# Three-layer graph attention on one core: the rows and the adjacency of the next batch loaded at other points of the pass, and the instruction orders of TensorE, VectorE and ScalarE written anew

## The chip, the core and the metric

The kernel runs on one core of a Trainium2 chip. TensorE (PE) does matrix products and transposes, VectorE (DVE) and ScalarE (ACT) empty its PSUM banks and do element-wise work, GpSimd (POOL) does small element-wise work, and SyncE (SP) issues nearly all DMAs. The metric is device time in microseconds. The kernel before took 1572.73 us (median of three runs, 1570.03 to 1574.24). All engines run their own instruction stream in order and meet only at semaphores.

## The reference, cut to what matters

```python
# x: (16, 512, 256), adj: (16, 512, 512), float32; 8 heads of 32
def graph_attention(x, bias, W, a_src, a_dst):          # used twice
    h = einsum('bnd,dhk->bhnk', x, W)
    s, t = h . a_src, h . a_dst                         # one number per row and head
    e = leaky_relu(s[..., :, None] + t[..., None, :], 0.2) + bias
    return softmax(e) @ h
attn = graph_attention(layer_norm(x), adj, W1, 8 heads) + x
x    = graph_attention(layer_norm(attn), adj, W2, 1 head) + attn
# last layer: scores Q K^T / sqrt(32) + gate bias + log(adj + 1e-9)
out  = softmax(scores + (x.w_g[:D])[:, None] + (x.w_g[D:])[None, :] + b_g + log(adj + 1e-9)) @ V + x
```

The 16 batches are independent of each other.

## The kernel before, in words

The two graph-attention layers ("A") of one batch run beside the last layer ("B") of the batch before. A first stretch does batch 0's A work and starts batch 1's. Then a loop of 14 passes (`Fori(0, B - 2)`, function `pair` on each engine) follows: a pass with number i does the biased attention of batch b = i, the second layer of batch a = i + 1, and the first layer of batch n = i + 2. `final` does what is left for batches 14 and 15, and `last` the biased attention of batch 15.

In a pass the biased attention has 32 units. Unit u is a `score` on PE (L1724), an addition of the logarithm of the adjacency with a row maximum on DVE (`unit`, L1279), an exponential on ACT (`exp`, L783), four transposes on PE (`turn`, L1732) and a copy out of PSUM on ACT (`keep`, L796). Four PSUM banks (`ring_b`) serve all of them in the fixed order of the list `Bb`; `ring_a` with two banks serves the A work in the order of the list `A`. A bank is refilled only when its last reader is done, so these lists and the order of calls in `pair` for PE, DVE and ACT have to agree. They are all written out by hand.

The A work of a pass, in order: `a_back` (L1668) turns the heads of layer one of batch a; DVE's `first_layer_rows` divides them (L1231, L1235) into `x2`; POOL adds `x_rows` (L630, `x2_ready`); DVE's `layer_norm(a, 1)` and `normalise(a, 1)` follow (L1137, L1156); PE turns them (`a_features`, L1556), multiplies by the attention vectors (`source_and_target`, L1576); DVE takes `target_maximum`, ACT makes `factor_rows` (L706 to L712) and `factor_columns`; `values_2` (L1604) and `second_layer` (L1681) end layer two. In between, for batch n, DVE does `layer_norm(n, 0)` and `normalise(n, 0)` on `x_rows`, and `adjacency_maxima` on `adj_rows`; ACT does `exp_adjacency` (L687), PE turns the result, ACT copies it out (`exp_adjacency_turned`, L697). The second half of a pass holds the eight heads of layer one of n (`g`, `weights`, `group`: L1624, L1210, L1648), the queries and keys, and at the end `b_back`, which turns the result of B.

SP's order in a pass (`round_of`): `keep_x3` (L534), `load_adj` (L488, 1 MB) after the exponentials of the previous adjacency are made, `load_x` (L484, 0.5 MB) after `x2_ready`, then the first half of the query and key strips (L497, L518), `load_log_adj(0)` (L492), the second half of the strips, `load_log_adj(1)` and `store` (L538). ACT's `adjacency_logarithm` (L741) turns each half of `log_adj` into its logarithm; half 1 has to have landed. ScalarE switches tables (ACT_TABLE_LOAD) between exponential and logarithm.

Of the kernel before, what the change touches and what calls it, by code (L numbers as in the profile page):

```python
# [110 lines left out]
def two_gat_layers_then_biased_attention(  # L111
# [34 lines left out]
    with ExitStack() as ctx:  # L146
# [196 lines left out]
        def emptied(name):  # L343
# [12 lines left out]
            + of(1, cols_fill(0) + exp_t_fills + value_1_fills(0)) + of(1, value_1_fills(1) + g_fills(0))  # L356
# [11 lines left out]
            a_back_fills(0, 1) + a_back_fills(2, 3) + a_feature_fills(1) + st_fill(1) + cols_fill(1)  # L368
            + value_2_fills(0) + g2_fill + value_2_fills(1),
# [5 lines left out]
            score_fills(*range(0, 4)) + turned_fills(0) + score_fills(4) + value_3_fills(0) + turned_fills(1, 2)  # L375
            + score_fills(5) + turned_fills(3, 4) + score_fills(6) + value_3_fills(1) + score_fills(7, 8)
            + turned_fills(5, 6) + score_fills(9) + turned_fills(7) + score_fills(*range(10, 13))
            + turned_fills(8, 9) + score_fills(13, 14) + turned_fills(10) + score_fills(15) + turned_fills(11)
            + score_fills(16) + turned_fills(12, 13) + score_fills(17) + turned_fills(14, 15) + feature_fills
            + score_fills(18) + turned_fills(16) + score_fills(19, 20) + q_fills + score_fills(21)  # L380
            + turned_fills(17, 18) + gate_fill + score_fills(22) + turned_fills(*range(19, 22)) + k_fills
            + score_fills(*range(23, 26)) + turned_fills(22) + score_fills(26) + turned_fills(23)
            + score_fills(27) + turned_fills(24, 25) + score_fills(*range(28, 31)) + turned_fills(26)
            + score_fills(31) + turned_fills(*range(27, 32)) + back_fills,
            4, counted("b_filled"), emptied("b"))
        BF = Banks(
            score_fills(*range(0, 4)) + value_3_fills(0) + turned_fills(0) + score_fills(4) + value_3_fills(1)
            + score_fills(5) + turned_fills(*range(1, 4)) + score_fills(6, 7) + turned_fills(4, 5)
            + score_fills(8, 9) + turned_fills(*range(6, 9)) + score_fills(10, 11) + turned_fills(9)
            + score_fills(12, 13) + turned_and_score_fills(range(10, 16), 4) + turned_fills(16) + feature_fills  # L390
            + turned_fills(17) + score_fills(20) + turned_fills(18) + score_fills(21) + turned_fills(19)
            + score_fills(22, 23) + q_fills + turned_fills(20) + score_fills(24) + gate_fill
            + turned_fills(21, 22) + score_fills(25) + k_fills + score_fills(26, 27)
            + turned_and_score_fills(range(23, 26), 5) + turned_fills(26, 27) + score_fills(31)
            + turned_fills(*range(28, 32)) + back_fills,
            4, counted("final_b_filled"), emptied("final_b"), used_once=True, follows=(Bb, Batch(B - 3)))
        BL = Banks(
            score_fills(*range(0, 5)) + turned_fills(0, 1) + score_fills(5, 6) + turned_fills(*range(2, 6))
            + value_3_fills(0) + value_3_fills(1) + score_fills(*range(7, 10)) + turned_fills(6)
            + score_fills(10, 11) + turned_fills(7) + score_fills(12) + turned_fills(8) + score_fills(13)  # L400
# [67 lines left out]
        def _(sp):  # L468
# [1707 lines left out]
```

## Time and profile before

| | us |
|---|---|
| median of the three runs | 1572.73 |
| the profiled execution's own time | 1570.03 |
| its span | 1568.2 |
| one pass, store to store, mean of 13 | 93.26 |
| PE busy in one such pass (mean) | 87.59 |
| DVE, ACT, POOL busy in one such pass (mean) | 65.94, 72.43, 13.48 |
| end of the last pass to the end of the span | 122.6 |

The 14 passes are over 80% of the time, and all look alike, so one pass is read closely, the one between the stores at 886.43 and 979.60 us. A line "A <- B" in a view of waits says that A sat idle until B released it.

### The profile page before, as it was taken

How to read it: one execution, taken by the hardware profiler on the slowest of the kernel's cores; microseconds unless marked ns; L12 is line 12 of the kernel's file. 1: busy time of each engine (PE TensorE's matmuls, PEld its weight loads, DVE VectorE, ACT ScalarE, POOL GpSimd, SP SyncE). 2: the span in 40 equal slices, each digit the busy share in tenths (PEclk: the TensorE clock that was granted, in tenths of full speed). 3: DMA queues.
4: the chain of work that ended last, by engine and by line, in shares of the span. 5: the costliest groups of instructions: out<-in, count | busy, mean ns of one | idle time of the engine just before them, and what ended most of it. 6: DMA issues, size and time to landing. Idle time of an engine off the chain costs nothing.

```text
span 1568.2 us, 32776 instructions
## 1 busy us (share of the span) xinstructions
PE 1423.6 (91%) x9680; PEld 891.6 (57%) x9680; DVE 1066.4 (68%) x3190; ACT 1158.0 (74%) x2336; POOL 218.2 (14%) x192
## 2 busy tenths in 40 slices
PE   4787998999999898999989999898999989899886
PEld 2343756556574665656556565655657466565654
DVE  5855666776667767666876766677666776766544
ACT  2326778787877878787787877878787787877897
POOL 1002020110201111020111101011020111102020
PEclk9999999999999999999999999999999999999999
DMA  6005041230504214040330504124050321404050
GB/s 159 14 1 136 8 112 59 62 113 20 155 0 98 78 42 133 20 128 27 75 101 21 155 0 109 67 54 121 20 155 0 93 83 38 138 20 116 1 136 14
DMA packets 64468, 113.06 MB, mean 72 GB/s; under 512 B 14871, under 2 KB 33175, under 8 KB 64439
## 3 DMA queue, kind: packets, MB, share of 16 engines
q1 hardware_dynamic: 63334, 112.17, 26.3%
q10 hardware_dynamic: 1104, 0.53, 0.2%
q8 instruction: 15, 0.25, 0.1%
q14 instruction: 15, 0.11, 0.0%
HBM read 44.44 MB, written 8.39 MB: 34 GB/s over the span
## 4 chain that ended last, share of the span: by engine, by line
issue 70%; PE 11%; POOL 10%; ACT 4%; DVE 3%; DMA 1%; POOLq 1%; SPq 0%; ACTq 0%; DVEq 0%
POOL x L630 2%; POOL q_lo L608 2%; POOL rstd L601 2%; PE heads_a L1648 1%; ACT logits L783 1%; POOL qk_f L639 1%; PE ring_a L1604 1%; DVE probs_a L1210 1%; PE ring_b L1702 1%; PE ring_b L1732 1%; POOL k_lo L608 1%; POOL ac_parts L616 1%; ACT turned L796 1%; PE ring_a L1576 1%; PE heads_b L1750 1%
## 5 line engine op out<-in xcount | busy, mean ns | idle before, releaser
L783 ACT ACTIVATE logits<-logits,row_max 128x512 f32<-128x512 f32 x512 | 366.2, 719 | 69.6 <-DVE row_max L1279 67.2
L1279 DVE CUSTOM_DVE_ANT_0 logits<-ring_b,log_adj 128x512 f32<-128x512 f32 x512 | 344.2, 688 | 106.6 <-issue 75.3
L796 ACT ACTIVATE turned<-ring_b 128x512 f32<-128x512 f32 x512 | 289.7, 594 | 130.2 <-PE ring_b L1732 129.3
L1210 DVE SCALAR_TENSOR_TENSOR probs_a<-ring_a,fc_cols,exp_adj_t 128x512 f32<-128x512 f32 x480 | 327.0, 744 | 13.7 <-PE ring_a L1624 13.7
L1732 PE MATMUL ring_b<-ident,logits 128*128 128x128 f32 x2048 | 293.7, 276 | 16.2 <-ACT logits L783 11.3
L1732 PEld LDWEIGHTS ring_b<-ident,logits 128*128 128x128 f32 x2048 | 239.0, 141 | 93.5 <-issue 25.3
L1648 PE MATMUL heads_a<-probs_a,v 128*32 128x512 f32 x1024 | 247.1, 603 | 3.4 <-ACT heads L736 1.7
L1648 PE MATMUL heads_a<-probs_a,fc_cols 128*32 128x512 f32 x1024 | 247.0, 602 | 0.0
L1724 PE MATMUL ring_b<-k_stack,q_stack 100*128 100x512 f32 x512 | 232.9, 484 | 3.2 <-ACT turned L796 2.2
L608 POOL TENSOR_TENSOR q_lo<-qk_f,q_hi 128x512 fp32r<-128x512 f32 x32 | 41.1, 1285 | 639.3 <-ACT q_hi L766 639.3
L1648 PEld LDWEIGHTS heads_a<-probs_a,v 128*32 128x32 f32 x1024 | 52.7, 109 | 128.7 <-issue 87.7
L1750 PE MATMUL heads_b<-turned,v 128*32 128x256 f32 x2048 | 122.7, 380 | 1.8 <-ACT turned L796 1.8
L1724 PEld LDWEIGHTS ring_b<-k_stack,q_stack 100*128 100x128 f32 x512 | 92.9, 191 | 46.0 <-issue 19.7
L1681 PE MATMUL heads_a<-v,probs_a 128*128 128x258 f32 x480 | 114.7, 381 | 0.1
L1750 PEld LDWEIGHTS heads_b<-turned,v 128*32 128x32 f32 x2048 | 64.1, 110 | 73.0 <-issue 33.3
L1604 PE MATMUL ring_b<-wv,feat_b 128*128 128x256 f32 x256 | 66.5, 405 | 39.4 <-DVE row_max L1279 39.4
L783 ACT ACTIVATION_READ_ACCUMULATOR logits<-logits,row_max 128x1 f32 x512 | 99.7, 195 | 0.0
L1681 PEld LDWEIGHTS heads_a<-v,probs_a 128*128 128x128 f32 x480 | 87.7, 190 | 11.1 <-DVE x L1259 0.3
L639 POOL TENSOR_TENSOR qk_f<-qk_f,x_kept 128x512 f32<-128x512 f32 x32 | 40.2, 1276 | 352.2 <-DVE qk_f L1216 352.2
L1257 DVE RECIPROCAL recip<-heads_a 128x1 f32<-128x1 f32 x60 | 10.1, 169 | 108.2 <-PE heads_a L1681 107.8
L1604 PEld LDWEIGHTS ring_b<-wv,feat_b 128*128 128x128 f32 x256 | 48.0, 196 | 61.8 <-DVE row_max L1279 56.1
L1216 DVE TENSOR_TENSOR qk_f<-ring_b,recip_b 128x512 f32<-128x512 f32 x32 | 20.6, 686 | 83.8 <-PE ring_b L1659 83.8
(128 smaller groups left out, 2131.3 us busy)
## 6 DMA issues: line engine op xcount, KB each, us to landing
adj_rows<-in_adj_dram SPq DMA_DIRECT2D x16, 1024.0 KB, 6.1
log_adj<-in_adj_dram SPq DMA_DIRECT2D x32, 512.0 KB, 3.4
q_stack<-q_hi SPq DMA_DIRECT2D x128, 128.0 KB, 2.3
k_stack<-k_hi SPq DMA_DIRECT2D x128, 128.0 KB, 2.4
x_rows<-in_x_dram SPq DMA_DIRECT2D x16, 512.0 KB, 6.7
q_stack<-q_lo SPq DMA_DIRECT2D x64, 128.0 KB, 2.4
k_stack<-k_lo SPq DMA_DIRECT2D x64, 128.0 KB, 2.4
x_kept<-x SPq DMA_DIRECT2D x16, 512.0 KB, 3.5
```

The lines of the kernel that those rows point to most:

```text
L608: ins = pool.tensor_tensor(low[:, m, :], qk_f32[:, m, :], high[:, m, :].bitcast(F32), ALU.subtract)
L639: pool.tensor_tensor(out_rows[:, rows, :], out_rows[:, rows, :], x3_kept[:, rows, :], ALU.add).then_inc(out_ready, 1)
L783: nc.scalar.activation(tile, tile, ACT.Exp, bias=row_max[:, it, h:h + 1], scale=-1.0, accum_out=row_sum[:, it, h:h + 1]).then_inc(probs_b_ ...
L796: nc.scalar.activation(turned[:, n % TURNED, :, t * P:(t + 1) * P], bank_b(ring, ("turned", u)).rearrange("p (j i) -> p j i", i=P), ACT.Co ...
L1210: nc.vector.scalar_tensor_tensor(probs_a[:, (p + 1) % 2, k, jt, :], bank_a(ring, ("g", h)), fc_cols[:, 0, jt, 32 + h:33 + h], turned_exp[: ...
L1279: nc.vector.tensor_tensor_reduce(logits[:, u % LOG_BUFS, :], bank_b(ring, ("score", u)), log_adj[:, it, :], -1.0, FAR, ALU.add, ALU.min, r ...
L1604: mm = nc.tensor.matmul(as_rows(bank)[:, t, :], features[:, k, it * P:(it + 1) * P], w[:, k, :], start=(k == 0), stop=(k == KT - 1))
L1648: mm = nc.tensor.matmul(heads_a[c:c + DH, :], stationary, probs_a[:, (p + 1) % 2, k, jt, :], start=(jt == 0), stop=(jt == IT - 1), tile_po ...
L1681: mm = nc.tensor.matmul(heads[:, 0:D + 2], probs[:, jt, it * P:(it + 1) * P], v2[:, jt, :], start=(jt == 0), stop=(jt == IT - 1))
L1724: nc.tensor.matmul(bank_b(ring, ("score", u)), q_stack[0:STACK, h, it * P:(it + 1) * P], k_stack[0:STACK, h, :], start=True, stop=True).th ...
L1732: mm = nc.tensor.transpose(bank_b(ring, ("turned", u))[:, jt * P:(jt + 1) * P], logits[:, u % LOG_BUFS, jt * P:(jt + 1) * P], ident[:])
L1750: mm = nc.tensor.matmul(heads_b[32 * g:32 * g + 32, tiles[0] * P:(tiles[1] + 1) * P], v3[:, jt, h * DH:(h + 1) * DH], turned[:, (4 * hf + ...
```

## The change

On SP, `load_x` stands at the very start of the round, right behind the store of the round before and ahead of `keep_x3`. `load_adj` no longer stands there: the adjacency of the batch after n is loaded in the middle of the round, behind `load_log_adj(0)` and its wait. The first such load is issued ahead of the loop, and one round is taken out of the loop because it has nothing left to load. The orders of calls on PE, DVE and ACT, and the bank lists, are new in `first`, `pair`, `final` and `last`. No instruction of PE, DVE or POOL is added or removed.

```diff
+            sp.wait_ge(exp_adj_ready, Batch(1).count(IT, IT))
+            load_adj(2)
+
-            def round_of(ring, n, a, b, into, following, source):
-
+            def round_of(ring, n, a, b, into, following, x_source, adj_source):
+
+                if n is not None:
+                    load_x(a, x_source)
                 keep_x3(b)
-                if n is not None:
-                    sp.wait_ge(exp_adj_ready, a.count(IT, IT))
-                    load_adj(source)
-                    load_x(a, source)
                 ring.wait_filled(sp, b, ("score", NU // 2 - 1))
                 queries(ring, b, a, 0)
                 gate_terms(a, 0)
                 keys(a, 0)
                 ring.wait_emptied(sp, b, ("score", 3 * NU // 4 - 1))
                 load_log_adj(0, following)
+                if adj_source is not None:
+                    sp.wait_ge(exp_adj_ready, n.count(IT, IT))
+                    load_adj(adj_source)
                 ring.wait_filled(sp, b, ("score", NU - 1))
...
-            with sp.Fori(0, B - 2) as i:
-                round_of(Bb, Batch(i, 2), Batch(i, 1), Batch(i), i, i + 1, i + 2)
-            round_of(BF, None, Batch(B - 1), Batch(B - 2), B - 2, B - 1, None)
+            with sp.Fori(0, B - 3) as i:
+                round_of(Bb, Batch(i, 2), Batch(i, 1), Batch(i), i, i + 1, i + 2, i + 3)
+            round_of(Bb, Batch(B - 1), Batch(B - 2), Batch(B - 3), B - 3, B - 2, B - 1, None)
+            round_of(BF, None, Batch(B - 1), Batch(B - 2), B - 2, B - 1, None, None)
```

ScalarE, start of `pair`:

```diff
+                adjacency_logarithm(b, 1)
                 exp(0)
-                adjacency_logarithm(b, 1)
                 exp(1)
                 keep(0)
+                keep(1)
                 exp(2)
                 exp(3)
-                keep(1)
                 keep(2)
+                keep(3)
                 exp(4)
                 a_features(A, a, 1)
-                keep(3)
                 exp(5)
+                exp(6)
                 keep(4)
                 factor_rows(A, a, a, 1)
-                exp(6)
                 a_features(A, a, 0)
```

VectorE, start of `pair`:

```diff
+                first_layer_rows(A, a, (0,))
                 unit(0)
-                first_layer_rows(A, a, (0,))
                 unit(1)
                 first_layer_rows(A, a, (1,))
...
                 normalise(a, 1)
+                unit(5)
+                unit(6)
                 layer_norm(n, 0)
-                unit(5)
                 target_maximum(A, a, a, 1)
-                unit(6)
+                unit(7)
                 normalise(n, 0, b)
-                g_low_part(a, 1)
-                values_3(Bb, b, 1)
-                unit(7)
                 adjacency_maxima(n, 0)
                 unit(8)
+                values_3(Bb, b, 1)
```

TensorE, start of `pair`:

```diff
+                a_back(A, a, (0, 1))
                 score(0)
-                a_back(A, a, (0, 1))
                 score(1)
                 a_back(A, a, (2, 3))
                 score(2)
                 score(3)
                 turn(0)
+                turn(1)
                 score(4)
                 values_3(Bb, b, 0)
-                turn(1)
                 turn(2)
+                turn(3)
                 score(5)
-                turn(3)
+                score(6)
+                score(7)
                 a_features(A, a, a, 1)
                 turn(4)
-                score(6)
+                score(8)
                 source_and_target(A, a, 1)
                 values_3(Bb, b, 1)
-                score(7)
-                score(8)
                 turn(5)
                 a_features(A, a, n, 0)
-                turn(6)
-                factor_columns(A, a, 1)
                 score(9)
+                factor_columns(A, a, 1)
+                turn(6)
                 values_2(A, a, (0,))
```

In `first`, `exp_adjacency` of batch 1 and one `adjacency_logarithm` stand earlier; in `final`, ACT's `exp(0)` now stands ahead of `adjacency_logarithm(b, 1)`. The rest of the new orders moves scores, turns, exponentials and copies by one to three places.

## Rows read from the trace of the kernel before

**Rows 1.** Windows from store to store: three passes and the sum of 13; columns in the header.

```profile
core 0: us, PE busy (x) PEld busy (x) DVE busy (x) ACT busy (x) POOL busy (x), PEclk, DMA share, GB/s
606.42:700.04 93.62, 88.47 (x608) 56.55 (x606) 65.92 (x201) 72.51 (x147) 13.47 (x12) 0.98 0.27 74
886.43:979.60 93.17, 87.41 (x609) 55.32 (x607) 65.94 (x201) 72.52 (x147) 13.50 (x12) 1.00 0.27 74
sum 1212.34, PE 1138.69 PEld 721.63 DVE 857.20 ACT 941.56 POOL 175.24; mean PE 87.59 PEld 55.51 DVE 65.94 ACT 72.43 POOL 13.48
```

**Rows 2.** The four longest waits of PE in the pass from 886.43 to 979.60: total us, times, longest.

```profile
PE ring_b L1604 <- DVE row_max L1279: 2.4, 2, 1.8
PE ring_a L1556 <- ACT exp_adj_t L697: 1.0, 1, 1.0
PE ring_a L1668 <- DVE x L1235: 0.9, 1, 0.9
PE ring_b L1732 <- ACT logits L783: 0.8, 2, 0.5
```

**Rows 3.** Timeline of PE in that pass: start, length, what, idle before it.

```profile
894.99 1.93 PE L1576 MATMUL ring_a<-feat_a,wa 128*64 128x512 f32 x4
898.77 1.99 PE L1604 MATMUL ring_b<-wv,feat_b 128*128 128x256 f32 x8 [1.85 <-DVE row_max L1279]
900.41 0.82 PE L1724 MATMUL ring_b<-k_stack,q_stack 100*128 100x512 f32 x2
905.14 1.93 PE L1604 MATMUL ring_a<-w,feat_a 128*128 128x256 f32 x8
```

**Rows 4.** Timeline of DVE at the same place.

```profile
892.19 1.37 DVE L1156 TENSOR_SCALAR heads<-x,mean_var,rstd 128x256 f32<-128x256 f32 x4
895.90 1.41 DVE L1137 BATCH_NORM_STATS2 stats<-x_rows 128x6 f32<-128x256 f32 x4 [2.33 <-DMA x_rows<-in_x_dram]
898.01 0.69 DVE L1279 CUSTOM_DVE_ANT_0 logits<-ring_b,log_adj 128x512 f32<-128x512 f32 x1
907.43 2.73 DVE L1249 SCALAR_TENSOR_TENSOR probs_a<-ring_a,fc_cols,exp_adj_t 128x512 f32<-128x512 f32 x4 [0.41 <-PE ring_a L1630]
```

**Rows 5.** Timeline of SP's DMA issues at the end and start of a pass.

```profile
881.22 0.39 SPq L492 DMA_DIRECT2D log_adj<-in_adj_dram  x1
888.39 0.38 SPq L488 DMA_DIRECT2D adj_rows<-in_adj_dram  x1
889.22 0.60 SPq L484 DMA_DIRECT2D x_rows<-in_x_dram  x1
```

**Rows 6.** Tile view of x_rows: landing time of its loads, issue to landing.

```profile
DMA to landing us min/median/max: 3.7/6.7/6.9
```

**Rows 7.** Timeline of ACT across the start of the same pass.

```profile
884.91 0.72 ACT L783 ACTIVATE logits<-logits,row_max 128x512 f32<-128x512 f32 x1 [0.60 <-DVE row_max L1279]
885.74 1.28 ACT L741 ACT_TABLE_LOAD   x1
889.50 0.72 ACT L783 ACTIVATE logits<-logits,row_max 128x512 f32<-128x512 f32 x1
```

**Rows 8.** Timeline of ACT at the start of the final stretch, where the logarithm comes first.

```profile
1444.02 1.15 ACT L741 ACTIVATE log_adj<-log_adj,eps 128x1024 f32<-128x1024 f32 x1 [1.83 <-DMA log_adj<-in_adj_dram]
1445.19 1.28 ACT L783 ACT_TABLE_LOAD   x1
```

**Rows 9.** Page, the part on DMA issues: KB each, median us to landing.

```profile
adj_rows<-in_adj_dram SPq DMA_DIRECT2D x16, 1024.0 KB, 6.1
```

**Rows 10.** Windows inside a pass: a stretch of lowered clock, the loads at a pass's start, the second strips.

```profile
616.00:622.50 6.50, 4.39 (x14) 2.76 (x13) 6.09 (x25) 3.44 (x7) 1.01 (x1) 0.81 0.00 0
609.00:616.00 7.00, 6.40 (x36) 4.22 (x35) 4.43 (x18) 6.78 (x15) 1.06 (x2) 1.00 0.87 291
959.90:974.80 14.90, 14.90 (x161) 7.24 (x163) 10.29 (x25) 12.22 (x25) 0.00 (x0) 1.00 0.61 148
```

**Rows 11.** Waits of PE in the first stretch, 0 to 140 us: the longest.

```profile
PE ring_a L1556 <- DVE qk_f L1156: 14.8, 1, 14.8
```

More of the change, by code:

```diff
@@ L872, in pair @@
                 exp(9)
-                values_2(A, a, (1,))
                 keep(8)
                 exp(10)
+                exp(11)
+                values_2(A, a, (1,))
                 factor_rows(A, a, n, 0)
@@ L941, in keep @@
                     keep_turned(BF, b, u)
+                exp(0)
                 adjacency_logarithm(b, 1)
-                exp(0)
                 exp(1)
                 keep(0)
+                exp(2)
                 keep(1)
-                exp(2)
                 exp(3)
+                keep(2)
                 a_features(AL, a, 1)
-                keep(2)
                 exp(4)
@@ L956, in final @@
                 exp(6)
+                factor_columns(AL, a, 1)
                 keep(4)
-                factor_columns(AL, a, 1)
                 exp(7)
+                exp(8)
                 keep(5)
-                exp(8)
                 values_2(AL, a, (0,))
@@ L1008, in final @@
                 exp(28)
+                keep(26)
                 exp(29)
                 exp(30)
-                keep(26)
                 keep(27)
+                exp(31)
                 keep(28)
-                exp(31)
                 keep(29)
@@ L1031, in last @@
                 keep(0)
+                keep(1)
                 exp(3)
                 exp(4)
-                keep(1)
                 keep(2)
@@ L1053, in last @@
                 keep(10)
+                exp(14)
                 keep(11)
-                exp(14)
+                exp(15)
                 keep(12)
-                exp(15)
                 keep(13)
+                exp(16)
                 keep(14)
-                exp(16)
+                exp(17)
                 keep(15)
-                exp(17)
                 keep(16)
                 exp(18)
+                keep(17)
                 exp(19)
-                keep(17)
+                exp(20)
                 keep(18)
-                exp(20)
                 exp(21)
@@ L1460, in final @@
                 unit(1)
+                first_layer_rows(AL, a, (1,))
                 unit(2)
-                first_layer_rows(AL, a, (1,))
+                layer_norm(a, 1)
+                values_3(BF, b, 0)
                 unit(3)
-                values_3(BF, b, 0)
-                layer_norm(a, 1)
+                normalise(a, 1)
                 unit(4)
-                values_3(BF, b, 1)
-                normalise(a, 1)
                 unit(5)
@@ L1472, in final @@
                 unit(7)
+                values_3(BF, b, 1)
                 unit(8)
+                g_low_part(a, 1)
                 weights_of_c_2(AL, a)
-                g_low_part(a, 1)
                 unit(9)
@@ L1913, in pair @@
                 score(18)
+                turn(15)
+                score(19)
                 g(0)
                 turn(16)
-                score(19)
+                turn(17)
                 g(1)
@@ L1920, in pair @@
                 g(2)
+                numerators(Bb, b, 1)
                 group(0, 0)
                 group(0, 1)
-                numerators(Bb, b, 1)
-                g(3)
-                score(21)
-                turn(17)
-                turn(18)
+                turn(18)
+                turn(19)
+                score(21)
+                turn(20)
+                g(3)
+                g(4)
+                score(22)
                 gates(Bb, b)
@@ L1952, in pair @@
                 score(29)
+                g(6)
                 group(1, 3)
```

381 lines of the change are left out of this document (189 added, 192 removed).

## The prediction

> **What bounds the kernel now.** I read the windows from store to store first, because 14 passes of the same work make up most of the span. In [rows 1] a pass is 93.2 us and PE is busy for 87.4 of them; ACT has 72.5, DVE 65.9 and POOL 13.5. So PE bounds the pass, and a change of order can give back no more than PE's gaps, 93.26 - 87.59 = 5.7 us, and a little inside the busy time. Next I read PE's waits for one pass [rows 2]: the four longest groups are 5.1 us together. Their places come from the timelines. Three of them lie in the first 20 us of the pass; the 1.0 us behind `exp_adj_t` lies later, where two banks carry four turned tiles. From there to the end of the pass PE has no idle entry.
>
> The costliest gap has a plain cause. In [rows 3] PE ends `source_and_target` at about 896.9 and starts `values_3(1)` at 898.77, after 1.85 us idle put down to DVE's row maximum. In [rows 4] DVE finished `normalise(a, 1)` at 893.56 and then stood 2.33 us for `x_rows`. Unit 5 is queued behind that wait, so its maximum comes at 898.7 and not before 895; ACT's `exp(5)`, `turn(5)` and the bank of `values_3(1)` wait for it. The view of SP's issues [rows 5] says why the rows are late: they are issued at 889.22 behind 1 MB of adjacency issued at 888.39. Their median landing is 6.7 us, the shortest of all 3.7 [rows 6].
>
> **What the change does to the x load.** It cannot be issued much earlier: it waits for `x2_ready`, POOL's second addition, which ends within 0.2 us of the present issue. What goes is the megabyte ahead of it. With only the store of 886.43 before it I take 3.7 us plus a little for sharing with `keep_x3`, now issued behind it: landing at about 893.2, bounds 892.9 (3.7 us) and 895.9 (6.7 us, as now). On DVE, `layer_norm(n, 0)` now stands behind units 5 and 6. Each is 0.61 us from start to start, so DVE reaches it at 893.56 + 1.2 = 894.8. The wait of 2.33 us goes; at the late bound 1.1 us of it stays. What is late next is the chain a-heads, `x2`, `layer_norm(a, 1)`, `normalise(a, 1)`, which ends at the same 893.56 as now.
>
> **The logarithm moved ahead of `exp(0)`.** Now ACT switches to the exponential, does `exp(0)` at 884.91, switches back at 885.74, takes the logarithm, switches a third time and does `exp(1)` at 889.50 [rows 7]. Afterwards the logarithm follows the one at the end of the pass before, with only copies between. Two switches of 1.28 us leave ACT, 2.57 us a pass. They do not leave PE's path, because ACT has 20 us to spare. The price is that `exp(0)` now waits for `log_adj` half 1. The start of the final stretch already has this order [rows 8]: the logarithm waits 1.83 us for its DMA and starts at 1444.02, the switch back at 1445.19, so `exp(0)` at 1446.5. The store of that pass is issued at 1445.64, 886.43 + 559.21 as the passes go; placed beside the store at 886.43 that is `exp(0)` at 887.3, 2.4 us later than now. `exp(1)` comes at 888.1, 1.4 us earlier than now. PE has nothing left ahead of `turn(0)` after 886.9, since `values_3(0)` stands behind it: I expect 1.2 us idle before `turn(0)` and 0.5 before `turn(1)`, where 0.57 (the shorter of the two waits of L1604) and 0.5 (L1732) of [rows 2] go. This 0.6 us more lies beside the feature chain on DVE and does not reach `source_and_target`, which I put at 895.2 (now 894.99), as scores 7 and 8 also stand ahead of it.
>
> The Trainium skill ("ScalarE: Activation LUTs", section Table sets: the hidden batching unit) says that exponential and logarithm share one set, so that going from one to the other costs no second load. The trace differs: a load of 1.28 us stands between them in [rows 7] and [rows 8]. The same page (section What ACT_TABLE_LOAD costs) gives a switch about 2.66 us with a drain; here a load takes 1.28 us and what is behind it starts at once. By the page's set rule the two removed switches would save nothing on ACT, by its drain 5.3 us; the sum for PE stays the same, since ACT is not its limit.
>
> **From `source_and_target` to `values_2`, on PE.** Now it is 905.14 - 896.9 = 8.2 us [rows 3]. After the change the same stretch holds `values_3(1)` 1.64 (898.77 to 900.41, [rows 3]), and by their spacing in that timeline four short pieces of about 0.4 (`turn(5)`, `turn(6)`, `factor_columns(1)`, `score(9)`) and `a_features(n, 0)` of 0.9: 4.1 us of work. One wait stays: DVE does `layer_norm(n, 0)` 894.8 to 896.9, `target_maximum` to 898.1, unit 7, then `normalise(n, 0)` 898.7 to 900.1, and PE's `a_features(n, 0)` follows that, 0.7 us idle. ACT's `factor_rows`, started by the target maximum, ends at 900.8, in time. So the stretch is 4.8 us, 3.4 less; minus the 0.2 of the later start, `values_2(0)` begins 3.2 us earlier.
>
> **Does the rest of the pass keep it?** DVE's `weights_2` moves from 907.4 to about 904.2, which is 3.2 as well. `exp_adjacency` on ACT depends on the last adjacency maximum and `factor_rows(n, 0)`, which come at about 911.7 and 913.7; it then starts some 2.7 us earlier than now. I therefore take 2.7 us a pass. The second half is dense on PE; its new order can cost or gain. For it and for all that I can't place I allow from 1.0 us gained (the whole gap of `exp_adj_t` in [rows 2]) to 1.9 lost (a new wait as long as the longest of the pass, 1.85).
>
> **The adjacency in the middle.** It is issued behind `load_log_adj(0)`, at about 24 us before the end of the pass, and its data is wanted 20 us into the next one: cost nothing there. It now shares the engines with the second half of the strips. That window moves 148 GB/s over 14.9 us [rows 10]; 1.05 MB more makes 218 GB/s, and 291 GB/s has been moved at a pass's start [rows 10]. The strips are wanted by unit 16 of the next pass only. The one consumer that is near is `log_adj` half 1, issued at 881.22 [rows 5] and, after the change, on the path of `exp(0)`. No row shows it behind a megabyte: from 0 to 6.1 us [rows 9]. I take 0, because between the adjacency and it SP issues 10 us of strips and the megabyte is gone by then. `keep_x3` has a whole pass to land.
>
> **Clock.** Two of the 13 passes (one is the 93.62 of [rows 1]) show a granted clock of 0.81 right behind the gap before `values_3(1)` [rows 10], a part of it at 1.2 GHz after PE had idled 2.1 us. Without that gap I count 0.3 us for each, 0.6 in all. The loop without its last round costs nothing: the same SP instructions stand behind the loop.
>
> **The ends.** The longest gap at the start, 14.8 us [rows 11], is the very first load and stays. Smaller ones can be moved a little by `exp_adjacency` standing earlier; in `final`, `exp(0)` first adds two switches. I take -1 us, from -5 to +3.
>
> **Sum.** Against the execution of 1570.03 us: 14 x 2.7 = 37.8, 0.6 for the clock, 1 for the ends, 39.4 off: 1530.6. The median of the runs is 2.7 us above that execution, so 1533.3, say 1534. Bounds: 14 x (3.2 + 1.0) + 0.6 + 5 = 64 off, 1508; and 14 x (2.7 - 1.9) - 3 = 8 off, 1565.
>
> **Rivals.**
> (A) As worked out, 1.8 to 3.6 us a pass: 1520 to 1547. Chance 0.56.
> (B) The gain is mostly given back. DVE's wait was only the last of several; with units 7 and 8 no longer between, PE waits for `normalise(n, 0)` and for `turn(0)`, and the dense half gets a gap of its own. For it: the chain to 893.56 is untouched, and PE's waits in [rows 2] have four different releasers. Against it: the wait of DVE is at the head of a queue that ACT and PE both wait for. 0.3 to 1.8 us a pass: 1547 to 1568. Chance 0.17. Within 0.3% (4.7 us, about what runs of this kernel can tell from no change): 0.08 more.
> (C) More than forecast: the gap at `exp_adj_t` and that before the second `a_back` (0.9) go too, 3.7 to 4.5 us a pass: 1505 to 1520. Speaks for it: the head rows of `a_back` are now divided ahead of unit 0. Against: two banks still carry four tiles. Chance 0.11.
> (D) Slower. `log_adj` half 1 lands late because the megabyte is in front of the strips, and since the logarithm now stands first on ACT, every exponential and copy is queued behind it. `turn(0)` slips with it, then unit 4 on DVE, then `normalise(a, 1)`. DVE reaches unit 4 at 891.0 and `turn(0)` is done at 888.5, so the first 2.5 us cost nothing; from there each us costs a us. It passes the 2.7 gained at 5.2 us of lateness; at the full 6.1 a pass loses 0.9 us, and if the dense half adds a wait of 1 us, 1.9: 1585 to 1600. Chance 0.08.
>
> **Numbers.** The likeliest is 1534. Range 1512 to 1562: it leaves out D, most of the no-change case, the edge of B and of C. Faster by over 0.3%: 0.84; within: 0.08; slower: 0.08.
>
> **What would show it.** Right: no wait of DVE for `x_rows` in the loop; `x_rows` lands in under 5 us; one logarithm switch and one exponential switch a pass, ACT busy near 70 us; store to store 90.5 us with PE busy still 87. Wrong: a pass above 92 us; ACT waiting for `log_adj` by more than 3 us; PE gaps of over 1 us in the second half; a landing of `x_rows` that DVE still waits for.

## The result and the profile after

The changed kernel takes 1550.35 us, median of 4 runs (1548.98 to 1550.63); the kernel before, timed beside it, takes 1573.34 (1570.03 to 1574.24). The ratio is 0.9852, 95% interval 0.984 to 0.9865: 23 us faster, about 0.6 of the gain that was forecast (1534), inside the range.

The profiled execution took 1550.27 us. The first lines of its page:

```profile
span 1548.5 us, 32727 instructions
...
PE 1438.7 (93%) x9680; PEld 907.2 (59%) x9680; DVE 1066.8 (69%) x3190; ACT 1128.0 (73%) x2310; POOL 217.7 (14%) x192
```

PE is busy for 93% of the span, so there is still little to gain but in its gaps and in its clock.

The windows from store to store answer to [rows 1]: two passes, a stretch inside the second, and the sum of 13 passes (us, then busy us and instructions of each engine, granted clock, DMA share, GB/s):

```profile
878.52:968.43 89.91, 86.98 (x606) 55.39 (x605) 65.93 (x199) 69.87 (x144) 13.45 (x12) 1.00 0.28 77
968.43:1060.19 91.76, 88.53 (x606) 56.66 (x605) 65.88 (x199) 70.30 (x146) 13.45 (x12) 0.98 0.28 75
970.70:976.00 5.30, 5.24 (x23) 4.40 (x24) 2.85 (x14) 3.17 (x8) 1.05 (x2) 0.68 0.61 211
...
sum 1189.26, PE 1146.41 PEld 731.96 DVE 856.29 ACT 914.35 POOL 174.41; mean PE 88.19 PEld 56.30 DVE 65.87 ACT 70.33 POOL 13.42
```

Thirteen passes went from 1212.34 to 1189.26 us, 93.26 to 91.48 each: 23.1 us less. The stretch up to the first store of the output became 2.6 us longer (233.30 before, 235.94 after), and the tail behind the last store of the loop 0.7 longer (119.23 up to the store of the last batch, now 119.92). That is the span, 19.7 us less.

The passes are of two kinds. Three have a granted clock of 1.00 and take 90.33, 89.91 and 90.03 us, 90.09 on average: 3.2 less than before. Ten are at 0.96 to 0.98 and average 91.90: 1.4 less. One of the ten is the first, 93.42 us at 0.96, with a longer gap of its own; the other nine average 91.73. Before, two of 13 were below 1.00. The stretch 970.70 to 976.00 shows what the 0.98 stands for: 5.3 us at 0.68, a part of it at 1.2 GHz. PE's busy time rose by 0.6 us a pass, from 87.59 to 88.19, though it does the same work; in the three passes at 1.00 it is 86.98.

What the x load was to do, it does. The tile view of `x_rows` (what DVE idled for, and the landing times) beside [rows 6], and DVE's wait in the stretch from 140 to 170 us:

```profile
  DMA x_rows<-in_x_dram: 9.2, 2
...
DMA to landing us min/median/max: 3.5/3.7/7.2
```

```profile
DVE stats L1145 <- DMA x_rows<-in_x_dram: 5.2, 1, 5.2
```

The median landing is 3.7 us instead of 6.7. Two waits are left in the whole run: the very first load, and one of 5.2 us in pass 0, the pass ahead of the first store. SP's issues show why that one stays, and what `log_adj` looks like in the loop (start, length, line, what):

```profile
144.60 0.60 SPq L491 DMA_DIRECT2D adj_rows<-in_adj_dram  x1
145.59 0.41 SPq L487 DMA_DIRECT2D x_rows<-in_x_dram  x1
...
955.53 1.55 SPq L500 DMA_DIRECT2D q_stack<-q_lo  x2
...
963.72 0.39 SPq L495 DMA_DIRECT2D log_adj<-in_adj_dram  x1
968.43 0.41 SPq L541 DMA_DIRECT2D out_dram<-qk_f  x1
970.92 0.38 SPq L487 DMA_DIRECT2D x_rows<-in_x_dram  x1
```

In pass 0 the adjacency that is now issued ahead of the loop stands right in front of the x load, so that the order of before is kept there. In the loop the x load stands behind the store alone, but half 1 of `log_adj` is issued at 963.72, behind the second strips.

PE's waits in the pass from 968.43 to 1060.19, beside [rows 2] (total us, times, longest):

```profile
PE ring_b L1740 <- DVE row_max L1287: 2.2, 1, 2.2
PE ring_a L1564 <- ACT fc_rows L720: 0.3, 1, 0.3
PE ring_a L1564 <- ACT exp_adj_t L705: 0.3, 1, 0.3
PE ring_a L1676 <- DVE x L1243: 0.3, 1, 0.3
```

The wait of 1.8 us before `values_3(1)` is gone, and those behind `exp_adj_t` and DVE's `x` have shrunk from 1.0 and 0.9 to 0.3. A new one of 2.2 us has come, ahead of `turn(0)` (L1740). The view names DVE here, because a row maximum ended 0.06 us after `exp(0)`; in the pass from 878.52 and in `log_early`, both below, the same entry waits for `exp(0)` ("ACT logits"). Timelines of ACT and of DVE at that place (idle time before an entry and its releaser in brackets), beside [rows 7] and [rows 4]:

```profile
967.28 1.15 ACT L749 ACTIVATE log_adj<-log_adj,eps 128x1024 f32<-128x1024 f32 x1 [2.38 <-DMA log_adj<-in_adj_dram]
968.45 1.28 ACT L791 ACT_TABLE_LOAD   x1
969.75 0.72 ACT L791 ACTIVATE logits<-logits,row_max 128x512 f32<-128x512 f32 x1
```

```profile
883.85 0.69 DVE L1273 TENSOR_TENSOR v<-ring_b,bv 128x512 f32<-128x512 f32 x1 [0.41 <-PE ring_b L1612]
...
975.63 0.69 DVE L1273 TENSOR_TENSOR v<-ring_b,bv 128x512 f32<-128x512 f32 x1 [1.96 <-PE ring_b L1612]
976.24 1.37 DVE L1164 TENSOR_SCALAR heads<-x,mean_var,rstd 128x256 f32<-128x256 f32 x4
```

And PE's timeline in two passes, first one at clock 1.00, then one at 0.98, beside [rows 3]:

```profile
880.49 1.36 PE L1740 MATMUL ring_b<-ident,logits 128*128 128x128 f32 x8 [1.95 <-ACT logits L791]
881.92 1.89 PE L1612 MATMUL ring_b<-wv,feat_b 128*128 128x256 f32 x8
887.26 1.93 PE L1584 MATMUL ring_a<-feat_a,wa 128*64 128x512 f32 x4
...
970.69 1.82 PE L1740 MATMUL ring_b<-ident,logits 128*128 128x128 f32 x8 [2.24 <-DVE row_max L1287]
972.74 2.86 PE L1612 MATMUL ring_b<-wv,feat_b 128*128 128x256 f32 x8
979.04 1.93 PE L1584 MATMUL ring_a<-feat_a,wa 128*64 128x512 f32 x4
```

Read them as a chain. ACT idles 2.4 us for half 1 of `log_adj` (13 such waits, 31.5 us in the run). Logarithm, table load and `exp(0)` follow, so PE idles ahead of `turn(0)`. In ten of 13 passes the granted clock falls right behind that: `values_3(0)` (L1612) takes 2.86 us instead of 1.89, and `turn(0)` with `turn(1)` 1.82 instead of 1.36. DVE waits 1.96 us for `values_3(0)`, 0.41 in the pass at 1.00, with `normalise(a, 1)` queued behind it, and that feeds `source_and_target` (L1584). From the store, `source_and_target` comes 8.74 us later in the pass at 1.00 (887.26 - 878.52) and 10.61 us later in the one at 0.98 (979.04 - 968.43): 1.87 us. The two passes differ by 1.85 in all; 0.3 of that is the longer gap (2.24 against 1.95).

### The profile page after: what moved, and what is told of

Read it like the earlier page. It is cut to its first block, busy times and chain, and to the rows that moved or that the text cites. A ratio compares the mean times of both kernels' runs of the same rounds, so it can differ in the third digit from the quotient of the medians.

```text
span 1548.5 us, 32727 instructions
## 1 busy us (share of the span) xinstructions
PE 1438.7 (93%) x9680; PEld 907.2 (59%) x9680; DVE 1066.8 (69%) x3190; ACT 1128.0 (73%) x2310; POOL 217.7 (14%) x192
## 4 chain that ended last, share of the span: by engine, by line
PE 69%; ACT 9%; SPq 7%; issue 6%; DVE 5%; DMA 3%; POOL 0%; ACTq 0%; DVEq 0%; POOLq 0%
PE ring_b L1740 12%; PE heads_a L1656 9%; PE ring_b L1710 7%; PE ring_a L1612 7%; PE ring_b L1732 6%; PE heads_b L1758 6%; PE heads_a L1689 5%; SPq L500 5%; PE ring_a L1584 4%; PE ring_a L1564 3%; PE ring_b L1612 2%; DMA log_adj<-in_adj_dram 2%; PE ring_b L1717 2%; ACT logits L791 2%; PE ring_a L1632 2%
## 5 line engine op out<-in xcount | busy, mean ns | idle before, releaser
L1740 PE MATMUL ring_b<-ident,logits 128*128 128x128 f32 x2048 | 297.9, 279 | 40.8 <-ACT logits L791 27.1
L1740 PEld LDWEIGHTS ring_b<-ident,logits 128*128 128x128 f32 x2048 | 241.4, 143 | 128.7 <-issue 55.0
L1656 PE MATMUL heads_a<-probs_a,v 128*32 128x512 f32 x1024 | 244.0, 601 | 2.8 <-DVE probs_a L1218 1.7
L1656 PE MATMUL heads_a<-probs_a,fc_cols 128*32 128x512 f32 x1024 | 243.9, 601 | 0.0
L1732 PE MATMUL ring_b<-k_stack,q_stack 100*128 100x512 f32 x512 | 227.5, 474 | 2.8 <-ACT turned L804 2.0
L1656 PEld LDWEIGHTS heads_a<-probs_a,v 128*32 128x32 f32 x1024 | 56.1, 110 | 126.2 <-issue 101.6
L744 ACT ACTIVATE heads<-heads_a 128x512 f32<-128x512 f32 x64 | 38.1, 595 | 66.5 <-PE heads_a L1656 66.3
L1612 PE MATMUL ring_b<-wv,feat_b 128*128 128x256 f32 x256 | 76.4, 452 | 0.1
```

The lines of the kernel that those rows point to most:

```text
L1612: mm = nc.tensor.matmul(as_rows(bank)[:, t, :], features[:, k, it * P:(it + 1) * P], w[:, k, :], start=(k == 0), stop=(k == KT - 1))
L1656: mm = nc.tensor.matmul(heads_a[c:c + DH, :], stationary, probs_a[:, (p + 1) % 2, k, jt, :], start=(jt == 0), stop=(jt == IT - 1), tile_po ...
L1732: nc.tensor.matmul(bank_b(ring, ("score", u)), q_stack[0:STACK, h, it * P:(it + 1) * P], k_stack[0:STACK, h, :], start=True, stop=True).th ...
L1740: mm = nc.tensor.transpose(bank_b(ring, ("turned", u))[:, jt * P:(jt + 1) * P], logits[:, u % LOG_BUFS, jt * P:(jt + 1) * P], ident[:])
```

## Experiments

Questions: is it the x load or the orders of the engines that gains, what does the late logarithm cost, and what is the lowered clock worth? The mean pass is that of 13 from store to store, in the profiled execution. Each ratio is against the kernel before, timed on the same chip. The moment of the first store varies by some us between kernels with the same code at the start, so the passes are compared first.

**The SP order alone** (`sp_only`): the kernel before, with the new loads of SP.

```
 def round_of(...):
+    load_x(a, x_source)
     keep_x3(b)
-    load_adj(source); load_x(a, source)      # with its wait
     ...
     load_log_adj(0, following)
+    load_adj(adj_source)                     # with its wait
```

> The kernel before with the new SP loads only; the instruction orders of PE, DVE and ACT stay old. Theory 1 (the changed kernel's gain is the x load that no longer lies behind the adjacency, and part of it is lost to a new gap before turn(0), which only the new orders have): DVE's 2.33 us wait for x_rows goes, exp(0) stays at its early place, PE's 1.85 us gap before values_3(1) goes and no clock drop takes its place. Store to store 91.0 us (93.26 - 2.3), in all 13 passes alike, 1573 - 32 = 1541 us, faster than the changed kernel (1550). Theory 2 (the new orders carry the gain, the loads alone only move DVE's wait to the next thing in its queue): a pass of 92.5 or more, 1562 to 1573 us.

Measured: 1547.11 us, ratio 0.9817 (0.9797 to 0.9837), mean pass 91.15, the clock of the execution 0.989. PE's waits in one pass:

```profile
PE ring_a L1561 <- ACT exp_adj_t L702: 1.0, 1, 1.0
PE ring_a L1673 <- DVE x L1240: 0.9, 1, 0.9
PE ring_b L1737 <- ACT logits L788: 0.8, 2, 0.5
PE ring_b L1609 <- DVE row_max L1284: 0.6, 1, 0.6
```

The wait before `values_3(1)` (L1609) shrinks from 1.8 to 0.6; the other three are those of [rows 2], unchanged. All 13 passes are at clock 1.00. The SP order alone is worth 2.1 us a pass, as much as the whole change or a little more: the first theory's pass, while its time was 6 us too low.

**The orders alone** (`orders_only`): the changed kernel, with the loads of SP as before (the reverse of that diff).

> The changed kernel with the SP loads of before (adjacency and x_rows at the start of the round, adjacency first). Theory 1: layer_norm(n, 0) now stands 1.2 us later in DVE's order, so DVE waits about 1 us for x_rows, and the gap of 2.2 us before turn(0) with the lowered clock behind it stays: a pass of 92.5 us, about 1562 us. Theory 2: close to the changed kernel, 1548 to 1554 us, because the orders alone carry the gain.

Measured: 1548.17 us (four executions, 1545.18 to 1556.57), 0.9843 (0.9806 to 0.988), mean pass 91.24. Three waits of one pass, one at clock 1.00:

```profile
DVE stats L1140 <- DMA x_rows<-in_x_dram: 1.3, 1, 1.3
ACT log_adj L744 <- DMA log_adj<-in_adj_dram: 1.8, 1, 1.8
PE ring_b L1735 <- DVE row_max L1282: 1.2, 1, 1.2
```

I had given this half next to nothing, and it gives 2.0 us a pass, the second theory's time. Units 5 and 6 ahead of `layer_norm(n, 0)` keep PE fed while the rows land late; 1.3 us of DVE's wait is left in the pass shown, and it is there in five of the 13 passes, the four at clock 1.00 among them. So each half removes the same wait, and they don't add: 2.1 and 2.0 alone, 1.8 together. The clock is in these means. In the passes at 1.00 alone the new orders take 90.82 with the old loads and 90.09 with the new ones, so that there the loads add 0.7 us to the orders. The new orders with the old loads and an early logarithm were not run. The logarithm waits 1.8 us here, without a megabyte in front of the strips, and 2.4 in the changed kernel.

**The logarithm's load early** (`log_early`): the changed kernel with half 1 of `log_adj` issued ahead of the second strips.

```
+    ring.wait_emptied(sp, b, ("score", NU - 1))
+    load_log_adj(1, following)
-    ring.wait_filled(sp, b, ("score", NU - 1))
     queries(ring, b, a, 1)
     gate_terms(a, 1)
     keys(a, 1)
-    ring.wait_emptied(sp, b, ("score", NU - 1))
-    load_log_adj(1, following)
```

> The changed kernel with the load of log_adj half 1 issued ahead of the second half of the strips instead of behind it. Theory 1 (ACT's wait of 2.38 us for this load is what holds exp(0), turn(0) and through them PE, and the idle PE is what the lowered clock follows): ACT no longer waits, exp(0) follows unit 0 directly, PE's gap before turn(0) shrinks from 2.2 us to under 0.5, granted clock 1.00 in nearly every pass, store to store about 89.0 instead of 91.5: 1550 - 33 = 1517 us. Rival (the feature chain on DVE bounds this stretch, the gap lies beside it and only the clock is lost): the clock comes back but nothing else, a pass of 90.0 as the four undisturbed passes have it now, about 1535 us. If neither the gap nor the clock matters: 1550.

Measured: 1522.72 us, 0.9674 (0.9652 to 0.9697), mean pass 89.40. One pass as a window, the issue of half 1 in the timeline of SP, and PE's entry behind the former gap:

```profile
949.19:1038.60 89.41, 87.89 (x606) 55.33 (x605) 65.83 (x201) 70.04 (x145) 13.46 (x12) 1.00 0.29 77
```

```profile
935.39 0.37 SPq L495 DMA_DIRECT2D log_adj<-in_adj_dram  x1
```

```profile
949.62 1.36 PE L1739 MATMUL ring_b<-ident,logits 128*128 128x128 f32 x8 [0.31 <-ACT logits L790]
```

The first theory's mechanism came, with a pass 0.4 us longer than it said. Half 1 is issued 13.8 us ahead of the store instead of 4.7. ACT's wait is gone, PE's gap is 0.3 us, and all 13 passes are at clock 1.00. Against the changed kernel it is 2.1 us a pass, 27.6 us in the median: moving one load past three calls is worth more than the whole change. Of the 2.1, 0.7 is what parts a pass at 1.00 of the changed kernel (90.09) from 89.40, so the delay itself; the other 1.4 is (91.90 - 90.09) x 10/13, what the lowered clock took, with the longer gap of the first pass in it (0.1 of the 1.4).

**`values_3(0)` into the gap** (`values_first`): the changed kernel, giving PE work that does not wait for `exp(0)`, and DVE the eviction ahead of unit 4; the bank list `Bb` follows.

```
 PE:   score(3)
+      values_3(Bb, b, 0)
       turn(0); turn(1); score(4)
-      values_3(Bb, b, 0)
 DVE:  layer_norm(a, 1)
+      values_3(Bb, b, 0)
       unit(4)
-      values_3(Bb, b, 0)
```

> The changed kernel with values_3(0) put ahead of turn(0) on PE, and ahead of unit 4 on DVE, so that PE has 1.7 us of work while exp(0) waits for log_adj. Theory 1: gap 0.5 us, no lowered clock, normalise(a, 1) no longer queued behind a late values_3(0) on DVE (it starts near 973.7 instead of 976.2 in the pass of the store at 968.43); a pass of about 88.8, 1550 - 36 = 1514 us. Rival (feature chain bounds the stretch): 1530 to 1535.

Measured: 1531.0 us, 0.9728 (0.9702 to 0.9755), mean pass 89.99; two of 13 passes below clock 1.00. PE's waits there:

```profile
PE ring_b L1740 <- ACT logits L791: 1.2, 1, 1.2
PE ring_b L1740 <- DVE row_max L1287: 0.5, 1, 0.5
```

The gap of 2.2 becomes 1.2 and 0.5. The rival's number came: the logarithm is as late as before (ACT waits 30.2 us for it in the run, 31.5 in the changed kernel), and the order only hides it in part. Eleven of 13 passes escape the lowered clock all the same.

**Early load in the old orders** (`old_orders_log_early`): `sp_only` with the edit of `log_early`. It fills the square of two by two.

> The kernel before with the new SP loads and, beside them, the load of log_adj half 1 ahead of the second strips; all instruction orders old. Theory (log_adj half 1 matters only where the logarithm stands first on ACT, as in the new orders): nothing more than the new SP loads alone gave, a pass of 91.2 us, 1545 to 1549 us. Then the new orders are worth 91.2 - 89.4 = 1.8 us a pass, but only with the early log_adj. Rival (the early log_adj helps in any order): a pass of 90.2 or less, under 1535 us.

Measured: 1546.6 us, 0.9824 (0.9797 to 0.9851), mean pass 91.17. The mean pass in the four cases, all with the new loads of SP:

```
                      half 1 late    half 1 early
orders of before         91.15          91.17
new orders               91.48          89.40
```

The old orders don't care when half 1 lands, because there `exp(0)` stands ahead of its logarithm. In the new orders the load is on the path. They are worth 1.8 us a pass once it is early, and cost 0.3 while it is late.

**`exp(0)` ahead of the logarithm again** (`exp0_first`): `log_early` with two calls exchanged on ACT, so that it switches tables twice more.

```
+    exp(0)
     adjacency_logarithm(b, 1)
-    exp(0)
     exp(1)
```

> The changed kernel with the early log_adj load (1522.7 us), but in the pass ACT does exp(0) ahead of the logarithm of half 1, as the kernel before did: two more table switches of 1.28 us a pass. Theory A (the two removed switches are on the path in the new orders, since turn(1) now stands right behind turn(0)): exp(1) ends about 4 us behind exp(0), PE idles some 3.5 us before turn(1) and the clock is lowered behind it in most passes; a pass of 91.5 to 93, 1552 to 1575 us. Theory B (ACT has 19 us to spare, the switches lie beside PE's work): 1520 to 1528 us.

Measured: 1583.53 us, 1.0061 (1.0039 to 1.0083), mean pass 94.21, 0.96 to 0.98 in all 13. Timelines of ACT and of PE, and a window behind the gap:

```profile
988.30 1.28 ACT L748 ACT_TABLE_LOAD   x1
989.60 1.15 ACT L748 ACTIVATE log_adj<-log_adj,eps 128x1024 f32<-128x1024 f32 x1
990.76 1.28 ACT L790 ACT_TABLE_LOAD   x1
992.06 0.72 ACT L790 ACTIVATE logits<-logits,row_max 128x512 f32<-128x512 f32 x1
```

```profile
993.00 1.11 PE L1739 MATMUL ring_b<-ident,logits 128*128 128x128 f32 x4 [3.94 <-ACT logits L790]
```

```profile
993.00:998.00 5.00, 5.00 (x22) 4.36 (x22) 1.42 (x5) 2.64 (x7) 0.31 (x1) 0.66 0.40 151
```

Two switches around the logarithm, 1.28 + 1.15 + 1.28 = 3.7 us, stand between `exp(0)` and `exp(1)`. In the new bank list `turn(1)` stands ahead of score 4 and `values_3(0)`, so PE idles 3.94 us and the clock falls in every pass. This is slower than the kernel before by 0.6%, and 61 us slower than `log_early`. The direction was expected, the size is above it.

**Both remedies** (`log_early_values_first`): the two edits above together.

> Both repairs of the gap before turn(0): log_adj half 1 early, and values_3(0) ahead of turn(0). Theory (the first repair closes the gap already; what is left of PE's idle time is 1.2 us a pass): nothing or 0.4 us a pass more, 1517 to 1524 us. Rival (the remaining bound is the feature chain, which values_3(0) on DVE held up): a pass of 88.5 or less, 1510 us.

Measured: 1529.65 us, 0.9713 (0.9692 to 0.9734), mean pass 89.97, five of 13 passes at 0.98. From PE's timeline, and two passes as windows:

```profile
961.26 1.09 PE L1739 MATMUL ring_b<-ident,logits 128*128 128x128 f32 x8 [1.95 <-ACT logits L790]
```

```profile
956.36:1047.26 90.90, 88.02 (x607) 56.76 (x606) 65.73 (x201) 70.06 (x145) 13.49 (x12) 0.98 0.28 76
1047.26:1136.68 89.42, 86.53 (x607) 55.34 (x606) 65.72 (x201) 69.85 (x145) 13.48 (x12) 1.00 0.29 77
```

Neither theory: with the load early, `values_3(0)` in front opens a gap of 1.95 us a few pieces later, ahead of `turn(2)`, and the clock falls behind it in some passes. It is 7 us worse than `log_early` alone. This run parts the gap from the clock: all 13 passes have the gap of 1.95 us, the five lowered ones take 90.89 and the other eight 89.39, as long as in `log_early` without the gap. So here the gap costs nothing by itself and the lowered clock 1.5 us, which five times over is about all of the 7 us. In both runs `source_and_target` starts 8.33 us behind the store when the clock is 1.00, and 9.8 when it is lowered.

**The adjacency at the start of the round, behind the x rows** (`adj_at_start`): the changed kernel, with the round of `load_x`, `keep_x3`, `load_adj` and no adjacency ahead of the loop.

```
-sp.wait_ge(exp_adj_ready, Batch(1).count(IT, IT)); load_adj(2)
 def round_of(...):
     load_x(a, source)
     keep_x3(b)
+    sp.wait_ge(exp_adj_ready, a.count(IT, IT)); load_adj(source)
     ...
     load_log_adj(0, following)
-    sp.wait_ge(exp_adj_ready, n.count(IT, IT)); load_adj(adj_source)
```

> The changed kernel, but the adjacency is loaded at the start of the round again, behind x_rows and x_kept, so nothing of it lies among the second strips. Theory (the adjacency in the middle delays the strips and log_adj half 1 by 0.5 us, and x_rows needs only to be ahead of it): ACT's wait for log_adj 1.8 us instead of 2.4, a pass 0.5 us shorter, about 1543 us. Rival 1 (its place does not matter): 1548 to 1552. Rival 2 (it now is late for the adjacency maxima): DVE waits for it, 1555 or more.

Measured: 1538.37 us, 0.9771 (0.975 to 0.9792), mean pass 91.11, first store at 229.91 instead of 235.94. ACT's wait for `log_adj` is 2.2 us on average, not 2.4 (13 waits, 28.0 us and 31.5). 6.0 us at the start and 13 x 0.37 = 4.8 in the passes make 10.8; the tail of this execution is 2.1 us longer, which leaves the 8.8 that it gained on the profiled execution of the changed kernel (the medians lie 12.0 apart). The megabyte needed to go from ahead of the rows, not into the middle. There it cost about 0.4 us a pass, half of it by the clock: four passes instead of three are at 1.00, and these average 89.89 against 90.09.

**Pass 0** (`log_early_adj2_early`): `log_early`, with `load_adj(2)` ahead of the strips of batch 0 instead of behind them.

```
 load_x(Batch(0), 1)
+sp.wait_ge(exp_adj_ready, Batch(1).count(IT, IT))
+load_adj(2)
 for q in range(QUADS):
     ...
-sp.wait_ge(exp_adj_ready, Batch(1).count(IT, IT))
-load_adj(2)
```

> The changed kernel with the early log_adj load, and the very first adjacency load of the new kind (batch 2) moved ahead of the first strips, where SP is idle, instead of right behind them. Theory (in the loop's first pass x_rows still lies behind this megabyte, so pass 0 kept DVE's wait of the kernel before; the first store comes 5 us too late for that reason): the first store 5 us earlier, the passes unchanged at 89.4 us, 1522.7 - 5 = 1518 us. Rival (pass 0 waits for the strips, whatever lies before x_rows): 1522 to 1524.

Measured: 1517.27 us, 0.9642 (0.9626 to 0.9659), mean pass 89.39, first store at 230.09 (233.89 in `log_early`). DVE's wait in pass 0 (5.3 us in `log_early`):

```profile
DVE stats L1143 <- DMA x_rows<-in_x_dram: 1.1, 1, 1.1
```

The first store comes 3.8 us earlier and the median is 5.5 lower. The two kernels ran on different chips.

**Early load with the adjacency at the start** (`log_early_adj_at_start`): `adj_at_start` with the edit of `log_early`.

> The changed kernel with the early log_adj load and the adjacency at the start of the round behind x_rows and x_kept. Theory (with log_adj early, the place of the adjacency matters in pass 0 only): passes 89.4 us as before, first store 5 to 6 us earlier, 1517 us. Rival (the adjacency among the second strips still costs each pass something): a pass of 89.0 or less, 1512 us or below. Other rival (at the start it delays x_kept or the maxima): 1523 or more.

Measured: 1517.66 us, 0.9642 (0.9626 to 0.9658), mean pass 89.41, first store at 229.95. The same as the run before. Once half 1 is early and pass 0 is repaired, it makes no difference where the megabyte stands, so long as it is behind the rows.

**The old order of `first`** (`log_early_adj2_early_old_first`): the same kernel with the calls and the bank list of the stretch before the loop as they were.

```
-  + of(1, exp_t_fills + cols_fill(0) + value_1_fills(0)) + ...
+  + of(1, cols_fill(0) + exp_t_fills + value_1_fills(0)) + ...
   ...
```

> As log_early_adj2_early, with the order of the first stretch (first, on PE, DVE and ACT, and its bank list) as in the kernel before. Theory (the new order of the first stretch gained nothing: SP's first strips were issued at 118.8, 121.0 and 123.8 us in three kernels with the old order and at 121.7 to 123.5 us in seven with the new): within 2 us of log_early_adj2_early, or 1 us faster. Rival (the new order of the first stretch is worth its share): 3 us slower or more.

Measured: 1516.06 us, 0.9633 (0.9617 to 0.9649), first store at 229.09, mean pass 89.39. The new order of `first` brings nothing that these runs can tell: the two intervals overlap. This is the fastest version, 34 us under the changed kernel and 58 under the one before.

## Why the prediction was only half right

Direction and range held; the median is 16 us above the forecast. By its own bounds case A (1520 to 1547, 1.8 to 3.6 us a pass) did not come: 1550.35 and 1.78 us a pass lie just inside rival B, which had a chance of 0.17 and named a wait for `turn(0)`. B did not name the clock, and the gap that it expected in the dense half did not come. Of the signs, those on `x_rows` and on ACT came; a pass of 90.5 us with PE busy for 87 did not (91.48 and 88.19). The working put this execution at 1530.6; it took 1550.3. The 19.7 us come from these steps.

**The x load: right.** Landing 3.7 us (forecast 3.7 and a little), no wait of DVE in the loop. That the megabyte in front was the cause, `sp_only` and the landing times show. What the prediction did not see is that either half would do: it put the whole gain on a chain that the new DVE order breaks by itself.

**The logarithm on ACT: right in size, wrong in what it does to the gap.** ACT lost its two switches (72.43 to 70.33 us busy). `exp(0)` was put at 0.9 us behind the store; it is 1.3 behind (969.75 - 968.43). The gap came in one piece, 1.95 and 2.24 us in the two passes shown, ahead of `turn(0)`, where I had 1.2 there and 0.5 ahead of `turn(1)`. The sum was nearly right; that it is one gap is what mattered next. The 0.6 us more were said to lie beside the feature chain and not to reach `source_and_target`. In a pass at clock 1.00 that is so: counted from the last `b_back`, it comes 13.01 us on instead of 12.72, 0.3 later where 0.2 was forecast.

**The clock: the step that failed.** I credited 0.6 us because the gap before `values_3(1)` goes, and did not ask the same of the gap that I was adding. The clock fell behind the new gap in ten passes. (91.90 - 90.09) x 10 = 18.1 us, of which 3.3 are the first pass with its gap of 3.6 us and the other nine took 1.6 each. The price of 0.3 us was right for the two passes of before (93.53 against 93.21), and wrong here. Passes at 1.00 gained 3.2 us, more than the 2.7 forecast: 13 x 3.17 = 41.2, less 18.1 is the 23.1 measured. `log_early` has neither the gap nor the clock loss; `exp0_first` has a longer gap and the loss in every pass. The number of passes could not have been read from before: there a gap of 1.8 to 2.1 us lowered the clock in two passes of 13 only.

**"The adjacency in the middle costs nothing": off by about half a us of wait.** The megabyte was to be gone by the time half 1 is issued. But the strips behind it are issued more slowly: the first q_lo pair took 1.55 us in the changed kernel and 1.23 in `log_early`, the second strips 10.7 us as a whole against 10.3 before. In the pass shown half 1 is issued 0.4 us ahead of the last `b_back` instead of 1.05 (881.22 in [rows 5], and 882.27). It lands in 3.3 to 3.7 us (3.2 to 3.7 before), so it is the issue that is late. It is waited for 2.4 us instead of the 1.8 of `orders_only`. A small term, but it feeds the very gap on which the clock hangs.

**From `source_and_target` to `values_2`, and the rest.** From the last `b_back` to `values_2(0)` it was 22.87 us, and is 20.52 in the pass at 1.00 (2.35 less, forecast 3.2) and 22.39 in the one at 0.98. The term that was too small is PE's work behind `source_and_target`: 5.3 us where 4.1 was summed up, with 0.3 of wait for the 0.7. That whole passes at 1.00 gain 3.2 is due to two gaps that I left in place, at `exp_adj_t` and before the second `a_back`; they shrank from 1.0 and 0.9 to 0.3 us. The second I had placed in the first 20 us of the pass, and PE's idle time as over behind `exp_adj_t`; it stands at the end, 0.9 us ahead of the store, and so outside the stretch that I worked out. Rival C named them and I gave it 0.11: its mechanism was partly right, its time was not.

**14 passes and the ends: wrong by 7 us.** Pass 0 got no gain, since `load_adj(2)` stands in front of its x load; that was in the diff to be read, at 144.60 and 145.59 above. With the 1 us for the ends I had 3.7 off where 3.3 were added. `adj_at_start` and `log_early_adj2_early` start 6 us sooner than the changed kernel; and `log_early_adj2_early` starts 3.8 sooner than `log_early`, from which it differs in that load alone. This shows that the place of that one load is most of it. Some us of the start differ between kernels without a cause in their code (`sp_only` stores first at 238.18), and of these I can say nothing.

So, against the forecast of that execution: 13 x 0.92 = 12.0 us in the passes (a gain of 2.7 forecast, 1.78 measured), 0.6 for the clock credit, 7.0 for pass 0 and the ends, 19.6 together.

**Rival D** had the right place (`log_adj` half 1 late, every exponential behind it) with a price from 5.2 us of lateness. Its statement that the first 2.5 us cost nothing was wrong for the same reason as the clock step, and by 0.7 us a pass even at clock 1.00 (90.09 against the 89.40 of `log_early`). What it describes at full strength, one can see in `exp0_first`.

What stays open: why three of the 13 passes, with the same gap, keep clock 1.00, and why a gap of about 2 us lowered ten passes here, five in `log_early_values_first` and two before.

## What to carry to other kernels

When a reorder puts an operation at the head of an engine's queue, its load has become critical: move its issue too, ahead of any bulk of transfers that is wanted later. And price a new idle gap of PE by what the clock does behind it, not by its length; the rows of before already hold an example (two passes at 0.98, [rows 10]), though not the price that it had here. Test the halves of a change alone: if both remove the same wait, the sum of them is no forecast.

## What the runs showed of the hardware

**Gap and clock.** In the changed kernel the gap ahead of `turn(0)` was 1.9 to 2.4 us in 12 passes and 3.6 in the first; ten were lowered. The three at 1.00 had gaps of 2.36, 1.95 and 2.06, so the length of the gap alone doesn't decide. In `exp0_first`, with 3.94 us, all 13 were lowered; in `values_first`, with 1.2 and 0.5, two; in `log_early`, with 0.3, none. In `log_early_values_first`, with 1.95 us in every pass, five were; in the kernel before, with 1.8 to 2.1, two. In `orders_only`, with 1.6 to 1.8 us ahead of `turn(0)` (2.5 in the first pass), nine were lowered, but these took only 0.6 us more than its other four (91.43 and 90.82), 0.4 without the first. So a pass below 1.00 has no one price: 0.3 us in the kernel before, 0.4 in `orders_only`, 1.5 in `log_early_values_first`, 1.6 in the changed kernel. It depends on who waits for the slowed matmuls. In the changed kernel it was DVE, for `values_3(0)` and ahead of the feature chain. In `orders_only` the four passes at 1.00 have a second gap of 1.1 to 1.2 us ahead of a later `turn`, and all but one of the lowered ones have none there: which fits with the slower PE using up a wait that would have come anyway.

**Table loads.** The Trainium skill ("ScalarE: Activation LUTs", section Table sets: the hidden batching unit) has exponential and logarithm in one set. The traces differ: `exp0_first` shows a load of 1.28 us in each direction. The kernel before has as many loads; two more of them a pass, put between `exp(0)` and `exp(1)` in the new orders, part `exp0_first` from `log_early` (94.21 and 89.40 us a pass).

**Issue is not free of traffic.** With the adjacency issued 5 us before (950.29, then 955.53), a pair of strip DMAs took SP 1.55 us to issue; 7 us behind it, in `log_early` (931.14, then 938.31), and without it in the kernel before, 1.23. In the changed kernel a pair took 1.31 to 1.76 in the 12 passes with an adjacency ahead of it; in `adj_at_start`, where it is issued elsewhere, 1.23 in all 13, and half 1 of `log_adj` is issued 5.0 us ahead of the store instead of 4.5 to 5.0.
